# A decoder layer's first attention from the differences of its two tokens, with four heads' queries split ahead of the rest

### Which function is being tuned?

```python
qkv = einsum('tbe,fe->tbf', query, in_proj_weight) + in_proj_bias   # t = 2, b = 256
q, k, v = split(qkv, 3)                     # 16 heads of 8; q scaled by 8 ** -0.5
rel_k = rel_pos_keys[clip(s - t, -16, 16) + 16][:, :, :8]
scores = einsum('btd,bsd->bts', q, k) + einsum('btd,tsd->bts', q, rel_k)
attn = softmax(scores) @ v
x = layernorm(x + attn @ out_w.T + out_b)
# cross-attention: 2 x 256 queries from x, 2 x 512 keys and values from ctx, mask, 16 heads of 8
x = layernorm(x + xattn(x, ctx, mask))
x = layernorm(x + top2_of_8_experts(x) + shared_expert(x))
```

### What was edited?

With two tokens, the softmax over two keys depends only on the difference of their scores. The new kernel forms xd, the second token minus the first, projects xd to a key difference and a value difference, and computes each query's one score difference; the two exponentials use its negative parts, and the output is the first value plus a probability times the value difference. Biases of queries and key differences come in by products with a one-row operand, the values' bias by ScalarE as it takes the transposed result. For the first token, x enters the output projection's PSUM bank by a product with the identity, and the layer norm reads PSUM. Of the first queries, four heads are split by ScalarE and VectorE, the other twelve by GpSimd. Inputs are loaded in other pieces and order, some from ScalarE's queue; the swapped copy of the mask is made by DMA on SyncE's queue, ahead of the key rows; the mask, context values and head rows are handled in other places of the order.

```diff
-            sp.dma_start(xw[:, 0:PROJ_W + P], x_t_w[:, 0:PROJ_W + P]).then_inc(in_xw, 16)
-            sp.dma_start(xw[:, PROJ_W + P:], x_t_w[:, PROJ_W + P:]).then_inc(in_x_rest, 16)
-            sp.dma_start(row[:, 0:ROW["out_b"][0]], rows[:, 0:ROW["out_b"][0]]).then_inc(in_bias, 16)
+            sp.dma_start(row[0:1, 0:ROW["bv"][0]], rows[0:1, 0:ROW["bv"][0]]).then_inc(in_bias, 16)
+            sp.dma_start(xw[:, PROJ_W:], x_t_w[:, PROJ_W:]).then_inc(in_xt, 16)
+            sp.dma_start(xw[:, 0:2 * P], x_t_w[:, 0:2 * P]).then_inc(in_w, 16)
+            sp.dma_start(xw[:, 3 * P:PROJ_W], x_t_w[:, 3 * P:PROJ_W]).then_inc(in_wv, 16)
             sp.dma_start(cw[:, :], ctx_w).then_inc(in_cw, 16)
-            sp.dma_start(col[:, :], cols).then_inc(in_col, 16)
-            sp.dma_start(xtok[:, :, :], x_tok).then_inc(in_x, 16)
-            sp.dma_start(row[:, ROW["out_b"][0]:], rows[:, ROW["out_b"][0]:]).then_inc(in_row, 16)
+            sp.dma_start(col[:, 0:2 * P], cols[:, 0:2 * P]).then_inc(in_col, 16)
             sp.dma_start(msk[:, :, :], mask).then_inc(in_mask, 16)
...
+            def swap_mask(half):
+                sp.wait_ge(mbias_ready, 2)
+                sp.wait_ge(mt_taken, half + 1)
+                for s in range(2):
+                    into, source = slice(TROWS * s, TROWS * (s + 1)), slice(TROWS * (1 - s), TROWS * (2 - s))
+                    sp.dma_start(mbias_s[into, 2 * half:2 * half + 2, :], mbias_t[source, 2 * half:2 * half + 2, :])\
+                        .then_inc(ms_ready[half], 16)
+
             for b in range(B):
+                swap_mask(b)
...
+            def split_q0():
+                n = QT * (H - SPLIT) * D
+                source = qf[:, 0, 0:n].rearrange("p (t h d) -> p t h d", t=QT, d=D)
+                rest = qf[:, 1, S - n:S].rearrange("p (t h d) -> p t h d", t=QT, d=D)
+                pool.wait_ge(rest_ready, 1)
+                for c in range(3):
+                    pool.tensor_copy(q_part(c, more_heads), source).then_inc(g_chain, 1)
+                chain[0] += 3
+                pool.wait_ge(g_chain, chain[0])
+                link(pool.tensor_tensor(rest, source, q_part(0, more_heads), ALU.subtract))
+                for c in range(3, 5):
+                    pool.tensor_copy(q_part(c, more_heads), rest).then_inc(g_chain, 1)
+                chain[0] += 2
+                pool.wait_ge(g_chain, chain[0])
+                pool.tensor_tensor(q_part(5, more_heads), rest, q_part(3, more_heads), ALU.subtract).then_inc(qx_by_g, 1)
...
+            pool.wait_ge(in_row, 16)
             inv_sqrt(1, 0)
+            mask_bias(1)
+            pool.memset(vx[:, :, :, D:D + 1], 1.0).then_inc(pads, 1)
+            pool.memset(vx[:, :, :, D + 1:VROWS], 0.0).then_inc(pads, 1)
+            split_q0()
...
+            act.dma_start(bk_col[:, :], cols[:, COL["bk"][1] - 4:COL["bk"][1]]).then_inc(in_bk, 16)
+            act.dma_start(vb_col[:, :], rows[0:1, 2 * P:3 * P].rearrange("o n -> n o"),
+                          allow_slow_non_contiguous=True).then_inc(in_vb, 16)
+            act.dma_start(bv_col[:, :], rows[0:1, ROW["bv"][0]:ROW["bv"][1]].rearrange("o n -> n o"),
+                          allow_slow_non_contiguous=True).then_inc(in_bv, 16)
+            act.wait_ge(in_w, 16)
+            act.dma_start(row[:, ROW["bo"][0]:], rows[:, ROW["bo"][0]:]).then_inc(in_row, 16)
+            act.dma_start(col[:, 2 * P:], cols[:, 2 * P:]).then_inc(in_col_b, 16)
+            act.dma_start(xtok[:, :, :], x_tok[:, QT:NT, :]).then_inc(in_x, 16)
...
+            take_self(0)
+            self_exp(0)
+            act.wait_ge(in_bk, 16)
+            key_part(0, 0)
+            take_self(1)
+            key_part(0, 1)
+            act.wait_ge(in_vb, 16)
+            act.wait_ge(turn_full, full("att_t0"))
+            act.activation(att_t[:, 0:S], turn[:, 0:S], ACT.Identity, bias=vb_col[:, :]).then_inc(turn_free, 1)
+            key_part(1, 0)
+            key_part(1, 1)
+            self_exp(1)
+            key_part(2, 0)
+            key_part(2, 1)
+            take_context(0)
+            act.wait_ge(kx_base, B)
+            act.wait_ge(pads, 8)
+            take_head(0)
+            take("x1_t0", x1_t[:, 0:S], turn[:, 0:S])
             take_mask(0)
-            take("x1_t0", x1_t[:, 0:S], turn[:, 0:S])
+
+            q0 = bank[4][:, 0:S]
+            act.wait_ge(turn_full, full("q0"))
+            act.activation(q_part(0, first_heads), by_tile(q0, first_heads), ACT.Copy).then_inc(q_high, 1)
+            act.wait_ge(q_high, 1)
+            for c in (1, 2):
+                act.activation(q_part(c, first_heads), q_part(0, first_heads), ACT.Copy).then_inc(qx_by_a, 1)
+            act.wait_ge(q_mid, 1)
+            act.activation(q_part(4, first_heads), q_part(3, first_heads), ACT.Copy).then_inc(qx_by_a, 1)
+            act.activation(qf[:, 0, 0:QT * (H - SPLIT) * D].rearrange("p (t h d) -> p t h d", t=QT, d=D),
+                           by_tile(q0, more_heads), ACT.Copy).then_inc(rest_ready, 1)
+            take_queries(0, bank[6], 1)
+            take_queries(1, bank[2], 1)
+            take_head(1)
+            take_context(1)
             take_mask(1)
-
...
+            take_queries(2, bank[4], 2)
...
-            pe.wait_ge(in_xw, 16)
-            for t in range(NT):
-                if t == 1:
-                    pe.wait_ge(in_x_rest, 16)
-                pe.matmul(bank[t][:, :], xw[:, PROJ_W + t * P:PROJ_W + (t + 1) * P], xw[:, 0:PROJ_W],
-                          start=True, stop=True).then_inc(qkv_ready, 1)
+            def self_bias(dst, t, k):
+                pe.matmul(dst, one[0:1, :], bias_t[0:1, t, k, :].unsqueeze(1).broadcast_to([1, QT, P]),
+                          start=True, stop=False, skip_group_check=True)
+
+            def queries(t):
+                for q in range(QT):
+                    at_ = PROJ_W + (QT * t + q) * P
+                    mm = pe.matmul(self_query(t)[:, q * P:(q + 1) * P], xw[:, at_:at_ + P], xw[:, 0:P],
+                                   start=False, stop=True, skip_group_check=True)
+                mm.then_inc(sq_ready, 1)
+
+            def key_gaps(t):
+                for q in range(QT):
+                    mm = pe.matmul(self_key(t)[:, q * P:(q + 1) * P], xd[:, q * P:(q + 1) * P], xw[:, P:2 * P],
+                                   start=False, stop=True, skip_group_check=True)
+                mm.then_inc(sk_ready, 1)
+
+            pe.wait_ge(pads, 1)
+            pe.wait_ge(bias_ready, 1)
+            self_bias(self_query(0), 0, 0)
+            pe.wait_ge(bias_ready, 3)
+            self_bias(self_key(0), 0, 1)
+            pe.wait_ge(in_xt, 16)
+            pe.wait_ge(in_w, 16)
+            queries(0)
+            pe.wait_ge(xd_ready, 1)
+            key_gaps(0)
+            pe.wait_ge(in_wv, 16)
+            for k in range(2):
+                for q in range(QT):
+                    lhs = xd[:, q * P:(q + 1) * P] if k else xw[:, PROJ_W + q * P:PROJ_W + (q + 1) * P]
+                    mm = pe.matmul(bank[2][:, k * S + q * P:k * S + (q + 1) * P], lhs, xw[:, 3 * P:PROJ_W],
+                                   start=True, stop=True)
+            mm.then_inc(vv_ready, 1)
+            pe.wait_ge(bias_ready, 4)
+            self_bias(self_query(1), 1, 0)
+            queries(1)
+            pe.wait_ge(sq_taken, 1)
+            self_bias(self_key(1), 1, 1)
+            key_gaps(1)
 
             pe.wait_ge(in_cw, 16)
...
-            context_values(0)
-            pe.wait_ge(ident_ready, 2)
+            pe.wait_ge(in_col, 16)
+            bias_row(bank[3], "out_b")
+            for q in range(QT):
+                pe.matmul(bank[3][:, q * P:(q + 1) * P], xw[:, PROJ_W + q * P:PROJ_W + (q + 1) * P], ident,
+                          start=False, stop=False, skip_group_check=True)
+            pe.wait_ge(ident_ready, 1)
             key_rest(0, 0)
             key_rest(0, 1)
-            pe.wait_ge(qkv_taken, 1)
-            context_values(1)
+            pe.wait_ge(att_ready, 1)
+            tiles_t(turn, att, 0).then_inc(turn_full, 1)
+            pe.wait_ge(sq_taken, 2)
+            context_values(0)
+            pe.wait_ge(turn_free, full("att_t0"))
+            product(bank[3], att_t[:, 0:S], cl("out_w"), P, True).then_inc(out_w0_full, 1)
             key_rest(1, 0)
             key_rest(1, 1)
 
...
-
             pe.wait_ge(sel_ready, 6)
             pe.wait_ge(kpart_ready, 5)
...
+            pe.wait_ge(sk_taken, 2)
+            head_rows(0)
+            bias_row(bank[4], "bq")
             pe.wait_ge(kpart_ready, 6)
...
+            mask_tiles(0)
+            keep_clock(4, turn)
 
             pe.wait_ge(x1_ready, 1)
             tiles_t(turn, x1, 0).then_inc(turn_full, 1)
             keep_clock(2, bank[3])
+            pe.wait_ge(in_col_b, 16)
             pe.wait_ge(turn_free, full("x1_t0"))
-            product(bank[7], x1_t[:, 0:S], cl("wq"), P, True).then_inc(turn_full, 1)
-            keep_clock(7, bank[0])
-
```

(130 more changed lines are left out.)

170 lines of the change are left out of this document (71 added, 99 removed).

### Where does the old version spend its time?

One profiled execution on the slowest core, in us unless ns is written; L12 is line 12 of the kernel. 1 busy time (PEld: TensorE's weight loads), 2 busy tenths in 40 slices (PEclk: granted clock), 3 DMA queues, 4 the chain that ended last, 5 costly groups with the idle time before them and its releaser, 6 DMA issues.

```text
span 154.3 us, 3470 instructions
## 1 busy us (share of the span) xinstructions
PE 141.7 (92%) x1148; PEld 88.9 (58%) x1148; DVE 119.3 (77%) x336; ACT 109.4 (71%) x218; POOL 53.3 (35%) x95
## 2 busy tenths in 40 slices
PE   5998998998998999999999889999999999999960
PEld 5445585542433333333333346989888888899940
DVE  5598875999867788879699526687996887778684
ACT  3116597468677688778867896878888988999700
POOL 8059010122597786849594910021000000000201
PEclk9999999999999999999999999999999999999996
DMA  5880334580203145252521000062006100000002
GB/s 138 246 325 0 127 130 124 164 225 2 72 2 85 57 100 151 81 144 72 142 73 63 4 0 4 4 201 78 0 2 227 45 0 0 4 0 0 4 0 68
DMA packets 7203, 12.21 MB, mean 79 GB/s; under 512 B 825, under 2 KB 2962, under 8 KB 7186
## 3 DMA queue, kind: packets, MB, share of 16 engines
q1 hardware_dynamic: 7042, 11.93, 25.7%
q10 hardware_dynamic: 144, 0.07, 0.1%
HBM read 10.93 MB, written 1.06 MB: 78 GB/s over the span
## 4 chain that ended last, share of the span: by engine, by line
PE 59%; DVE 13%; issue 11%; POOL 9%; ACT 4%; DMA 2%; POOLq 1%; DVEq 0%; ACTq 0%
PE bank L949 16%; PE bank L977 14%; PE bank L838 6%; DVE region_j L1179 5%; PE bank L711 4%; PE bank L820 3%; PE bank L826 3%; PE bank L800 2%; POOL split L418 2%; PE bank L682 2%; DMA region_x<-x_t_w 2%; PE bank L702 2%; POOL qx L427 2%; PE bank L695 2%; POOL qx L426 1%
## 5 line engine op out<-in xcount | busy, mean ns | idle before, releaser
L1179 DVE CUSTOM_DVE_ANT_0 region_j<-bank,mbias 128x512 bf16<-128x512 f32 x64 | 41.5, 688 | 9.7 <-PE bank L800 9.0
L600 ACT ACTIVATE region_p<-bank 128x512 f32<-128x512 f32 x64 | 34.9, 600 | 13.9 <-PE bank L826 13.6
L949 PE MATMUL bank<-x_parts,split 128*128 128x256 f32 (+1 forms) x156 | 31.9, 329 | 0.6 <-DVE region_x L1188 0.6
L977 PE MATMUL bank<-h_parts,split 128*128 128x256 f32 (+1 forms) x156 | 31.0, 326 | 0.0
L949 PEld LDWEIGHTS bank<-x_parts,split 128*128 128x128 f32 x156 | 23.7, 189 | 4.3 <-issue 0.8
L977 PEld LDWEIGHTS bank<-h_parts,split 128*128 128x128 f32 x156 | 23.8, 189 | 2.8 <-issue 0.3
L402 POOL TENSOR_TENSOR rstd<-vare,row 128x2 f32<-128x2 f32 x6 | 5.0, 826 | 57.8 <-DVE vare L1125 57.7
L418 POOL TENSOR_TENSOR split<-raw,split 128x512 fp32r<-128x512 f32 x18 | 22.9, 1278 | 0.4 <-ACT split L503 0.2
L838 PE MATMUL bank<-region_p,vx 128*16 128x256 f32 x256 | 19.2, 384 | 0.0
L520 ACT ACTIVATE region_m<-bank,col 128x256 f32<-128x256 f32 (+1 forms) x26 | 13.6, 554 | 4.6 <-PE bank L949 4.6
L1334 DVE TENSOR_TENSOR h_parts<-region_p,h_parts 128x512 fp32r<-128x512 f32 x18 | 12.4, 691 | 5.4 <-ACT h_parts L530 4.9
(11 more groups left out here) (158 smaller groups left out, 212.2 us busy)
## 6 DMA issues: line engine op xcount, KB each, us to landing
raw<-w SPq DMA_DIRECT2D x18, 256.0 KB, 2.7
region_p<-weights SPq DMA_DIRECT2D x8, 256.0 KB, 3.8
heads<-region_p SPq DMA_DIRECT2D x1, 768.0 KB, 3.2
kx<-heads SPq DMA_DIRECT2D x12, 64.0 KB
region_p<-ctx_w SPq DMA_DIRECT2D x1, 640.0 KB, 6.5
kx<-heads SPq DMA_DIRECT2D x12, 48.0 KB
region_m<-mask SPq DMA_DIRECT2D x1, 512.0 KB, 7.7
region_x<-x_t_w SPq DMA_DIRECT2D x1, 320.0 KB, 3.1
```

Source lines behind the costliest of these rows:

```text
L600: act.activation(pt[:, (2 * r + s) % (2 * GH), 512 * j:512 * j + 512], a_bank(("T", r, j, s))[:, :], ACT.Exp, scale=HEAD_SCALE).then_inc(a ...
L949: mm = pe.matmul(bank[s % 4][:, cols], lhs[2 * o][:, w], rhs[:, b:b + n, :].rearrange("p b n -> p (b n)"), start=(k == 0), stop=(k == 2))
L977: mm = pe.matmul(down_bank(g)[:, 0:width], lhs[2 * o + 1][:, (hc + i) * P:(hc + i + 1) * P], rhs[:, s % SLOTS, i * width:(i + 1) * width], ...
L1179: dve.tensor_tensor_reduce(junk[:, n % 4, :], v_bank(("S", r, q, s))[:, :], mbias[:, q, :], 1.0, LOWEST, ALU.add, ALU.max, rowmax[:, 2 * b ...
```

### What were the times without the change?

| | |
|---|---|
| median of three runs | 155.38 us |
| profiled execution's own time | 156.21 us |
| its span, first to last instruction | 154.3 us |
| PE busy | 141.7 us (92%) |
| DVE busy | 119.3 us (77%) |
| ACT busy | 109.4 us (71%) |
| POOL busy | 53.3 us (35%) |
| mean granted TensorE clock | 0.991 of full speed |

### What was predicted before the run?

One dependent chain from first transfer to first masked score product (29.79 us) was taken to bound the start. Gains of 4.1, 0.46 and 0.65 less 0.6 gave 4.6 us; 0.6 given back, net 4.0: 151.4 us, range 150.2 to 153.2.

### What happened to the run time?

Slower: a run takes 3.6% more time than it did.

The changed kernel takes 161.81 us (median of four runs; 160.79 to 162.08 without the longest) against 155.63 us: a ratio of 1.0364, 95% interval 1.0284 to 1.0444. It is slower, and a saving of 4 us had been forecast. Executions of kernels with this front lie up to 8.5 us apart, and comparisons leave the longest ones out. At the start TensorE's products take about twice as long as later (a pair of 128-wide ones 0.85 us in the lines from 8.04 us on, 0.44 us at the full rate), although the granted clock is recorded as 1.00 there.

The account below looks back on a forecast made before the run.

Parts of the forecast that it names:

- I put the transposes at 11.8 us.: Attention-tile transposes before the loop, at 15.89 us before, behind context products and two key remainders: 4.1 us gained, not 5.5.
- Splitting only four heads shortens pieces ..., 0.65 us in all.: Front before the head-pair loop: splitting four heads shortens pieces such as a 0.63 us copy, gaining 0.65 us in all.
- Taking the residual in by an identity product: Front before the loop: the identity product saves the residual addition, 0.42 us, with its gap 0.46.
- The context values between transposes and output product: Front before the loop: context values placed between transposes and output product cost 0.6 us.
- The third pair's scores and the second mask half should wait some 0.6 us.: Early in the loop: key-row loads start only about 1.6 us earlier, behind two mask transfers, giving back some 0.6 us.
- Later stages keep their durations.: After the front: later stages take as long as before, so the net 4.0 us shift reaches the end.
- the weights to be needed late enough: Expert weights, issued behind key rows and 5.5 us in landing, come little earlier but are needed only late in round two.
- The sentence on the slower outcome: Queue order delays mask, key rows and first weights, loop waits 4 us; lower clock at start: 156 us; slower, chance 0.05.
- VectorE's savings: Chain before the attention-tile transposes: the two-token difference removes about 5.5 us of VectorE work.

Follow-up runs that it names:

- key rows from other data: Changed kernel with the first token's key rows read from the mask input, loads issued right behind the store: 162.79 us, ratio 1.0387.

### Why was the prediction wrong?

The main cause is the way the biases come in. Four one-row products, two for queries and two for key differences, stand ahead of everything that matters on TensorE. Without them, and without VectorE's work on their rows, the kernel (which then leaves these biases out) took 154.94 us instead of 161.81, a ratio to the kernel before of 0.9864 instead of 1.0364. In the traces the context's key product began at 13.03 us with them and at 8.79 without, and everything up to the first masked product moved by the same 4.2 us. The changed kernel's rows give the parts: 0.63 us because TensorE waited for the bias rows until 4.99 us, while the inputs let it start at 4.36; 2.03 us for the first two products, which ran at the half rate of the start; 0.62 us each for the other two (10.59 to 11.21, 11.85 to 12.48). That is 3.9 of the 4.24 us. Nearly all of the rest is in the full products behind those two, which took 0.64 and 0.55 us, against 0.44 and 0.45 without one-row products between them.

The distance between forecast and measurement can be added up. The forecast put the first masked product 4.6 us earlier than before, and it came 0.36 us later: 4.96 us, of which 4.24 go with the bias products. The wait for key rows was 1.83 us longer than forecast. The granted clock, which fell behind it, cost 1.85 us and had not been forecast. Together this is 8.64 us, the 4.0 us that were forecast and the 4.64 us by which the first expert product was late. Against the forecast the bias products are thus the largest part; against the kernel before they only used up what the front had gained, and the wait and the clock made the kernel slower. These two did not go with the bias products: in the trace without them the wait was 1.06 us, the clock fell to 0.53, and of 3.88 us gained at the masked product 1.1 us reached the end.

**"I put the transposes at 11.8 us."** This is the step that failed. The sum set the context's products, released by a 640 KB transfer, and two key remainders ahead of the transposes, and no one-row product: it put at nothing a term that the change names and whose price stood in the trace before (0.69 us for one such product at 15.15 us). Nor did it set there the self-attention's own products, which filled TensorE from 7.02 to 10.59 us and, with the other two bias rows, to 13.03. The transposes came at 16.44 us; without the bias products they came at 12.21, close to the forecast, though in part by luck: the output bias's one-row product and the identity products (1.17 us, 14.84 to 16.01 in the changed kernel) were missing from the sum too, and the key product began at 8.79 us instead of the 9.59 that it used. So 3.7 of the 4.1 us of that term were there, and 4.2 were spent on the biases.

**"Splitting only four heads shortens pieces ..., 0.65 us in all."** Right: from the query product to the turned queries it took 2.62 us before (21.58 to 24.20) and 1.95 after (23.07 to 25.02). Taking the residual in by an identity product did its part as well: from the output product to the statistics 1.31 us before, 0.65 after. The context values between transposes and output product cost 0.23 us, not 0.6 (1.11 us from one to the other, 0.88 before, when idle products stood there). But a term was missing: the normed tiles were done at 20.90 us and transposed only at 22.13, since mask transposes and idle products (eight instructions in 1.06 us from 21.23) stood before them on TensorE; from statistics to transposes it took 3.93 us, 2.59 before.

**"The third pair's scores and the second mask half should wait some 0.6 us."** Right mechanism, wrong size. The wait was 2.42 us, as the loads of the key rows began 5.57 us later than before instead of earlier: 2.56 us for the store's later issue, which follows from the late key product, 1.8 us for a slow landing of that store (5.04 us, 3.2 before), 1.2 us for the mask's copy on the same queue. And its consequence was not forecast at all: TensorE worked 0.69 us from 31 to 34 us, the granted clock fell to 0.53, and that cost 1.85 us more. Filling the wait with idle products kept the clock at 1.00 and gave these 1.85 us back, but the products themselves took longer than the wait. With half the mask's copy on another queue the trace had neither wait nor clock loss, and a span of 155.9 instead of 159.0 us; but the store landed after 3.2 us there. With the copy left in its place and only a longer warm-up, a trace in which the store landed after 3.3 us had a wait of 0.46 us and the clock at 1.00. So how much the mask's place costs, apart from the store's landing, is open, and so is why the store landed late.

**"Later stages keep their durations."** Right for the changed kernel: the first expert product came 4.64 us later than before, the end 4.7. It would not have held for a kernel as early as forecast: with the bias products out and the mask's copy moved, ScalarE waited 1.45 us for the first expert weights, whose loads stand behind all key rows, the lead over the kernel before fell from 3.46 us at the first value product to 2.25 at the first expert product, and the time stayed at 154.93 us. The forecast of 151.4 us took the weights to be needed late enough; in such a kernel they were not.

**The other side.** The sentence on the slower outcome named key rows, mask and weights that wait 4 us, and the lower clock at the start, at 156 us. The wait for key rows came (2.42 us), and so did the lower clock, though behind that wait, from 34 to 42 us, and not at the start, where the granted clock is recorded as 1.00. The sentence had the chance too low at 0.05, named a time 5.8 us below what was measured, and did not see the one-row products either.

The Trainium skill, "TensorE: Matmul & The Clock Gate", section LDWEIGHTS (loading the stationary operand), says that "A 32×128 weight load takes the same time as a 128×128 weight load": it is the columns that count. This case's trace agrees for one row: the weights of the one-row products took 0.145 us each (two in 0.29 us at 10.59 us), those of the full ones 0.13 us (four in 0.52 us at 11.21 us).

### What carries over to other kernels?

A bias by a one-row product cost TensorE as much here as the product that it corrects (0.69 us for 256 columns against 0.71 us; 0.62 against 0.64 and 0.55 from start to start), so price it at the full width and look at what stands behind it in that engine's queue, above all at the very start, where products took twice as long. Before crediting VectorE's savings, write down the new order of TensorE line by line up to the product in question. When one long queue issues several chains of loads, moving the start of a stage forward brings the next entry of the queue to the front: here the wait for key rows, and where that was gone, a wait of 1.05 or 1.45 us for the expert weights. Behind the waits of 2.42 and 1.06 us the clock fell and took 1.85 and 1.76 us more, so a wait on TensorE is not to be priced by its length alone.

### What did the runs show of the hardware that was not expected?

The rate of TensorE at the start has two outcomes for one order of products. In the changed kernel's trace a group of two 128-wide calls went from 1.06 us to 0.71 at about 10.6 us, just as a one-row product began; in two other traces with the same order from 4.99 us on (key rows from other data, longer warm-up) this did not happen, the key product took 3.62 instead of 1.88 us, and the rate rose only at about 22 us, which made the front 5.8 us later. The granted clock's records show 1.00 in all these stretches, so the half rate is seen in the durations alone. In the two traces without the one-row products the rate rose at about 8 us, and in the kernel before at about 8.3. What stood before each late rise was a run of full products broken by one-row products; that these are the reason is an inference.

The Trainium skill, "TensorE: Matmul & The Clock Gate", section "What's actually happening", says that it is "run-variable" how many products at a kernel's start run at the lower clock. The two outcomes here, 10.6 and 22 us, agree, and lie far apart; but that the half rate is the lower clock the granted clock of 1.00 does not show.

A longer warm-up without any rest, 36 products in 4.02 us, did not lift the rate before the one-row products.
